# A new instruction order in the middle periods of a fused linear-attention, MLP and mixture-of-experts kernel

## The edit

The VectorE list is rewritten. In periods after the first, the kv products are issued as explicit pairs; the gate, residual and head scale of batch p-1 and p-2 come after the third scan, the first sum (`first_sum`) ahead of the third pair, and the split of the MLP's input right behind `choose`. The attention split moves from the start of a period to the end of the one before, ahead of the last MLP product. On TensorE the first sum over keys moves from before `values(coming, 0)` to behind `values(coming, 1)`, right in front of the MLP's first product (except in period 0), and the last sum over keys one MLP step earlier; there are two `keep_busy` matmuls fewer before the MLP's transposes. ScalarE issues `gate_abs`, `gate_soft` and `first_norm` before the routing norm. GpSimd waits for a pair of kv products before queries 9 and 13, has its table writes at d = 4 to 11 instead of 0 to 7, and the records have two buffers.

```diff
-        where = s1("where", [P, 2, TT], I32)
-        record = s1("record", [P, 2, TT, 4], I32)
+        where = s1("where", [P, 2, 2, TT], I32)
+        record = s1("record", [P, 2, 2, TT, 4], I32)
...
-                if b == 0 and d < HD - 2:
+                if d < HD - 2 and (b == 0 or d in (9, 13)):
...
-                if j == 2 * UNITS[b] - 1 and b + 1 < U:
-                    pool.wait_ge(recorded, 16 * 2 * T0[b + 1])
-                    pool.sem_inc(record_free, 1)
-
-            pool.sem_inc(record_free, 1)
+                    out=table_dram, out_offset=bass.IndirectOffsetOnAxis(ap=where[:, b % 2, k, t:t + 1], axis=0),
+                    in_=record[:, b % 2, k, t, :], in_offset=None).then_inc(recorded, 16)
+
+            def give_record(written):
+                pool.wait_ge(recorded, 16 * 2 * T0[written])
+                pool.sem_inc(record_free, 1)
+
             for p in range(U):
                 for d in range(HD):
                     query(p, d)
-                    if p >= 3 and d < 2 * UNITS[p - 3]:
-                        write_record(p - 3, d)
+                    if p >= 3 and 4 <= d < 4 + 2 * UNITS[p - 3]:
+                        write_record(p - 3, d - 4)
+            give_record(1)
             for b in range(U - 3, U):
+                if b == U - 1:
+                    give_record(U - 1)
...
-                keep_busy(up_ps[0][:], 5)
+                keep_busy(up_ps[0][:], 3)
...
                 if head >= 0:
                     out_proj(head)
+                if p == 0:
+                    sum_keys(0, 0)
                 if routed >= 0:
                     x3_turn(routed)
-                if p < U:
-                    sum_keys(p, 0)
                 if coming < U:
                     values(coming, 0)
                 if routed >= 0:
@@ -874,6 +877,8 @@
                     mlp_turn(head)
                 if coming < U:
                     values(coming, 1)
+                if 0 < p < U:
+                    sum_keys(p, 0)
                 for f in range(MB + 2):
                     if head >= 0:
                         mlp_step(head, f)
@@ -890,10 +895,12 @@
                         sum_keys(p, 2)
                     elif f == 4 and p + 2 < U:
                         zn_turn(p + 2)
+                    elif f == MB and p < U:
+                        keep_busy(up_ps[1][:], 3)
+                        sum_keys(p, 3)
+                        keep_busy(up_ps[1][:], 3)
                     elif f == MB + 1 and p < U:
-                        keep_busy(up_ps[0][:], 5)
-                        sum_keys(p, 3)
-                        keep_busy(up_ps[0][:], 3)
+                        keep_busy(up_ps[0][:], 2)
                         head_var(p)
...
                     queries(coming)
+                    gate_abs(coming)
+                    gate_soft(coming)
+                if head >= 0:
+                    first_norm(head)
                 if routed >= 0:
                     route_norm(routed)
-                if coming < U:
-                    gate_abs(coming)
-                    gate_soft(coming)
-                if routed >= 0:
                     route_x3(routed)
-                if head >= 0:
-                    first_norm(head)
                 if coming < U:
                     keys(coming)
...
-                if d % 2 == 1 and d + 1 < HD:
-                    key_value(b, d + 1)
-                    key_value(b, d + 2)
...
-                dve.wait_ge(record_free, b + 1)
+                late(dve, record_free, b - 1)
...
-                def step(d):
+                def step(*columns):
                     if p < U:
-                        scan(p, d)
-
-                if p > 0 and coming < U:
-                    attn_split(coming)
-                if p < U:
-                    key_value(p, 0)
-                    key_value(p, 1)
-                step(0)
+                        for d in columns:
+                            scan(p, d)
+
+                def pair(d):
+                    if p < U:
+                        key_value(p, d)
+                        key_value(p, d + 1)
+
                 if p == 0:
+                    pair(0)
+                    step(0)
                     second_start()
-                step(1)
-                if p == 0:
-                    step(2)
-                    step(3)
+                    step(1)
+                    pair(2)
+                    step(2, 3)
+                    pair(4)
                     attn_split(1)
-                if head >= 0:
-                    head_gate(head, 1)
+                    attn_stats(2)
+                    step(4, 5)
+                    pair(6)
+                    step(6)
+                    decay_log(1)
+                    mean_square(2)
+                    scales(2)
+                    step(7)
+                    pair(8)
+                    step(8, 9)
+                    pair(10)
+                    step(10)
+                    for i, (raw, w) in enumerate([(raw_1, w1), (raw_3, w3)]):
+                        dve.wait_ge(w_mlp_hi, i + 1)
+                        low_part(w, raw[:], w_mlp)
+                    head_gate(0, 0)
+                    step(11)
+                    pair(12)
+                    step(12, 13)
+                    pair(14)
+                    step(14, 15)
+                    attn_split(2)
+                    continue
+
+                pair(0)
+                step(0, 1)
+                pair(2)
+                step(2)
+                head_gate(head, 1)
                 if routed >= 0:
                     residual(routed)
+                head_scale(head)
+                step(3)
+                if routed >= 0:
                     route_stats(routed)
-                if head >= 0:
-                    head_scale(head)
                 if p + 2 < U:
                     attn_stats(p + 2)
-                if p == 0:
-                    step(4)
-                    step(5)
-                    step(6)
-                else:
-                    step(2)
                 if routed >= 0:
                     route_shift(routed)
                 if coming < U:
                     decay_log(coming)
-                if p > 0:
-                    step(3)
                 if p + 2 < U:
                     mean_square(p + 2)
-                if p > 0:
-                    step(4)
-                if head >= 0:
-                    first_sum(head)
+                first_sum(head)
+                pair(4)
+                step(4, 5)
                 if p + 2 < U:
                     scales(p + 2)
                 if routed >= 0:
                     choose(routed)
-                if p > 0:
-                    step(5)
-                if head >= 0:
-                    mlp_split(head)
-                if p > 0:
-                    step(6)
-                for f in range(MB):
-                    if head >= 0:
-                        mlp(head, f)
-                    if f == 2 and p == 0:
-                        for i, (raw, w) in enumerate([(raw_1, w1), (raw_3, w3)]):
-                            dve.wait_ge(w_mlp_hi, i + 1)
-                            low_part(w, raw[:], w_mlp)
-                    if f == 2 and p < U:
-                        head_gate(p, 0)
-                    if f == 2 and routed >= 0:
-                        place(routed)
-                    step([7, 9, 11, 12, 13, 15][f])
-                    if f == 0:
-                        step(8)
-                    elif f == 1:
-                        if routed >= 0:
-                            numbers(routed)
-                        step(10)
-                    elif f == 4:
-                        step(14)
-                    if p == U:
-                        if f == 2:
-                            expert_low(ew1, raw_e1, ew1_hi, 0, ew1_split)
-                        elif f == 4:
-                            expert_low(ew2, raw_e2, ew2_hi, 0, ew2_split)
+                mlp_split(head)
+                pair(6)
+                step(6, 7)
+                mlp(head, 0)
+                pair(8)
+                step(8)
+                mlp(head, 1)
+                step(9)
+                pair(10)
+                if routed >= 0:
+                    numbers(routed)
+                step(10)
+                mlp(head, 2)
+                if p < U:
+                    head_gate(p, 0)
+                step(11)
+                if routed >= 0:
+                    place(routed)
+                pair(12)
+                mlp(head, 3)
+                if p == U:
+                    expert_low(ew1, raw_e1, ew1_hi, 0, ew1_split)
+                step(12, 13)
+                pair(14)
+                mlp(head, 4)
+                step(14, 15)
+                if p + 2 < U:
+                    attn_split(p + 2)
+                mlp(head, 5)
+                if p == U:
+                    expert_low(ew2, raw_e2, ew2_hi, 0, ew2_split)
```

(16 more changed lines are left out.)

## What the kernel has to compute

```python
def linear_attention_block(x, ...):               # x: (4, 512, 256), 16 heads, key width 8, value width 16
    xn = rmsnorm(x, ln1_w)
    q, k, v = xn @ Wq, xn @ Wk * scaling, xn @ Wv
    gk = log_sigmoid(xn @ Wkg1 @ Wkg2 + bkg2) / 16.0
    g = xn @ Wg + bg
    def step(S, inp):                             # over the 512 tokens of a sequence
        qt, kt, vt, gt = inp
        S = S * exp(gt)[..., None] + kt[..., None] * vt[..., None, :]
        return S, einsum('bhk,bhkd->bhd', qt, S)
    o = silu(g) * normalized_per_head(scan(step, ...))
    x = x + o @ Wo
    xn2 = rmsnorm(x, ln2_w)
    return x + silu(xn2 @ W1) * (xn2 @ W3) @ W2   # hidden width 704

def moe(x, ...):                                  # 8 experts, top 2, hidden width 1024
    logits = x @ gate_w + gate_b
    ...                                           # softmax of the two best, times alpha of the expert
    for each expert: out += (gelu(x @ w1 + b1) @ w2 + b2) * weight

x = x + linear_attention_block(layernorm(x))
x = x + moe(layernorm(x))
```

## Baseline

| | |
|---|---|
| median of 3 runs | 611.45 us (608.43 to 614.26) |
| the profiled execution | 606.5 us, span 604.8 us |
| TensorE (PE) busy | 520.8 us, 86% |
| VectorE (DVE) busy | 368.7 us, 61% |
| ScalarE (ACT) busy | 288.2 us, 48% |
| GpSimd (POOL) busy | 279.0 us, 46% |
| granted TensorE clock, mean | 0.926 of full speed |
| scans of the states, VectorE | 64, 76.7 us, from 27.3 to 252.3 us |
| kv products, VectorE | 64, 65.6 us |
| query products, GpSimd | 64, 90.2 us, after 149.6 us of idle time |

### Its profile

How to read it: one execution, slowest core, us unless ns; L and a number is a source line. 1 busy time by engine, 2 the same in 40 slices (tenths; PEclk the granted TensorE clock), 3 DMA queues, 4 the chain that set the end, 5 groups by cost and what they waited for, 6 DMA issues and landing times.

```text
span 604.8 us, 9700 instructions
## 1 busy us (share of the span) xinstructions
PE 520.8 (86%) x3234; PEld 416.4 (69%) x3234; DVE 368.7 (61%) x671; ACT 288.2 (48%) x526; POOL 279.0 (46%) x248
## 2 busy tenths in 40 slices
PE   8589889998899777988975899999999978898980
PEld 3454357765575555656831599999999978798980
DVE  3699997698789869451541354336535476466351
ACT  4565366238412731175320464538545677476350
POOL 2044633342345554440605523555653576668544
PEclk9889898999898868998985899999999999899996
DMA  7693323224322410050062332334432266435231
GB/s 231 183 282 105 105 70 106 69 71 139 105 71 69 139 37 0 1 184 26 1 203 80 99 134 35 43 53 115 100 52 44 40 179 207 130 107 114 41 48 12
DMA packets 41092, 57.92 MB, mean 96 GB/s; under 512 B 6917, under 2 KB 27418, under 8 KB 40922
## 3 DMA queue, kind: packets, MB, share of 16 engines
q1 hardware_dynamic: 31770, 47.07, 24.5%
q0 software_dynamic: 9280, 10.31, 9.9%
HBM read 46.41 MB, written 12.26 MB: 97 GB/s over the span
## 4 chain that ended last, share of the span: by engine, by line
PE 31%; issue 11%; DMA 6%; POOL 4%; DVE 3%; ACT 1%; DVEq 0%; POOLq 0%; ACTq 0%
DMA out_dram<-y_out,row_out 5%; PE up_ps L367 3%; PE up_ps L368 2%; PE up_ps L369 2%; PE ring L625 2%; PE ring L367 2%; PE ring L369 2%; PE ring L368 2%; PE res_ps L369 2%; PE res_ps L368 2%; PE res_ps L367 2%; POOL routing_table L553 2%; PE mix_ps L369 2%; PE mix_ps L367 2%; PE mix_ps L368 2%
## 5 line engine op out<-in xcount | busy, mean ns | idle before, releaser
L545 POOL TENSOR_TENSOR qs<-state_all,q_sb 128x512 f32<-128x512 f32 x64 | 90.2, 1417 | 149.6 <-DVE state_all L1347 103.7
L592 POOL DMA_INDIRECT out_dram<-y_out,row_out x42 | 84.7, 2016 | 74.3 <-DVE y_out L1693 61.5
L1347 DVE TENSOR_TENSOR_SCAN state_all<-mix_ps,kv 128x512 f32<-128x512 f32 x64 | 76.7, 1208 | 0.1
L1256 ACT CAST hidT<-hid 128x1024 fp32r<-128x1024 f32 x42 | 42.1, 1052 | 68.2 <-PE res_ps L369 62.7
L1333 DVE TENSOR_TENSOR kv<-vrep,k_sb 128x512 f32<-128x512 f32 x64 | 65.6, 1063 | 4.2 <-DMA vrep<-v_rows 4.2
L579 POOL DMA_INDIRECT landing<-normed_rows,row_in x46 | 48.0, 1043 | 24.5 <-POOL row_in L576 16.2
L553 POOL DMA_INDIRECT routing_table<-record,where x32 | 36.2, 1131 | 47.0 <-DVE where L1489 39.1
L1678 DVE TENSOR_TENSOR hidT<-hid,hidT 128x1024 fp32r<-128x1024 f32 x42 | 49.6, 1221 | 12.7 <-ACT hidT L1256 12.7
L367 PE MATMUL up_ps<-xT,ew 128*128 128x256 f32 x168 | 47.8, 284 | 8.7 <-DVE xT L1664 7.1
L367 PE MATMUL ring<-ew,hidT 128*128 128x256 f32 x168 | 50.1, 298 | 2.7 <-DVE hidT L1678 2.7
L368 PE MATMUL ring<-ew,hidT 128*128 128x256 f32 x168 | 48.1, 287 | 0.0
(11 more groups left out here) (237 smaller groups left out, 1383.8 us busy)
## 6 DMA issues: line engine op xcount, KB each, us to landing
vrep<-v_rows SPq DMA_DIRECT2D x64, 256.0 KB, 3.4
raw_e<-in_L_ffn_fc_w_dram SPq DMA_DIRECT2D x16, 1024.0 KB, 5.7
xin<-in_L_attn_x_dram SPq DMA_DIRECT2D x4, 512.0 KB, 5.6
v_rows<-vT SPq DMA_DIRECT2D x8, 256.0 KB, 2.1
out_dram<-x SPq DMA_DIRECT2D x4, 512.0 KB, 3.0
normed_rows<-x SPq DMA_DIRECT2D x4, 512.0 KB, 3.4
b_bc<-in_L_ffn_fc_b_dram SPq DMA_DIRECT2D x1, 1024.0 KB, 6.0
landing<-normed_rows,row_in POOLq DMA_INDIRECT x46, 3.5
```

What stands on the lines that cost most here:

```text
L545: nc.gpsimd.tensor_tensor(qs[d % QS][:, 0:w], state(b, d), q_sb[b % 2][:, 0:w], ALU.mult).then_inc(qs_ready, 1)
L592: nc.gpsimd.indirect_dma_start(out=out_rows, out_offset=bass.IndirectOffsetOnAxis(ap=row_out[:, h:h + 1], axis=0), in_=y_out[:, h, :], in_ ...
L1256: nc.scalar.copy(hidT[0][:, fs, :], hid[:, fs, :]).then_inc(hid_hi, 1)
L1347: V.tensor_tensor_scan(state(b, d), decay_ps[:, 0:w], kv[n % 4][:, 0:w], initial, ALU.mult, ALU.add).then_inc(state_ready, 1)
```

## A guess before measuring

TensorE was taken as close to the bound, VectorE close behind. Gains of 9 us from shorter waits and 1.5 from fewer busy-keeping matmuls, less 4.5 of new waiting, net 6 us: 605.5 us, range 598 to 613.

## On the chip

Run time went down by 4.3%.

The change took the kernel from 612.86 us (median of 4, 608.43 to 614.81) to 585.01 us (583.73 to 590.09): a ratio of 0.9571, interval 0.9491 to 0.9651. The profiled execution took 583.73 us, its span is 581.8 us, 23.0 us less than the span before.

The account below looks back on a forecast made before the run.

Parts of the forecast that it names:

- two scans and the attention split ahead of the MLP's last product cost 4.5 us: About 3.8 us of VectorE work before that product, charged as 1.5 us of TensorE waiting in each of three periods.
- GpSimd's waits for kv pairs as a cost: In the slower case, these waits and the delayed last MLP product cost about 2.5 us in each of two periods.
- The way to a slower kernel: If VectorE sets the period, nothing is won at the front: 616 us; slower by over 1% had chance 0.12.
- VectorE was late for the first sum at 145.64 us: Period 2: first sum came behind a kv pair; the MLP's first product waited 2.81 us, and could start about 3 earlier.
- the front: Period up to the MLP's first product: reordered VectorE work shortens TensorE's waits, 9 us with all four periods counted.
- the move of the first sum over keys: On TensorE, it leaves the path to the transposes and fills what is left of the MLP's first-product wait; unpriced separately.
- 3.5 us in each of the third and fourth period: Gain at the front of periods 2 and 3 from shorter TensorE waits, about 3.5 us each.
- 1 us in each of the second and fifth: Gain from shorter TensorE waits in the second and fifth periods, 1 us each, part of the 9 us.
- the fewer busy-keeping matmuls: Two fewer on TensorE in a period, taken at 0.2 us each, add about 1.5 us of gain in all.

## Review

### Why the prediction was wrong

The prediction forecast a gain of 6 us and 605.5 us; the kernel took 585.01 us, outside the range of 598 to 613. The direction was right, and so was the bound as it was named: TensorE, with VectorE close behind.

**The main cause.** VectorE's list was rewritten so that most of its kv products no longer run beside GpSimd's queries and its outputs for TensorE come before work that can wait. With the new VectorE order alone the kernel took 595.51 us against 610.63, 15.1 us of the gain. The new ScalarE order carries another 8 us: with ScalarE's old order in the changed kernel it took 593.06 us against 585.01. Without the new one VectorE's early first sum waits 2.3 to 3.2 us for its input in each of three periods, and TensorE's waits for ScalarE's copy of the routing's input grow from 1.6 to 5.9 us. These two make up most of the 26 to 28 us.

**What failed: "two scans and the attention split ahead of the MLP's last product cost 4.5 us".** The prediction took VectorE's work as fixed and only moved about. It wasn't: a pair of kv products took 2.34 us right behind a scan, beside the GpSimd query that this scan releases, and 1.28 us elsewhere. All 64 took 65.6 us before and 50.9 us after. That freed 14.7 us of VectorE, and the wait of 1.27 us in front of the last product went away instead of growing. When GpSimd's odd queries were made to wait for the pair, with nothing else touched, the kernel gained 10.6 us. When 16.2 us of plain work were put back on VectorE in the changed kernel, it lost 6.1 us, though the ranges of the two overlap. The durations were in the profile: the median of one kv product was 0.68 us and the mean 1.06.

**What failed: GpSimd's waits for kv pairs as a cost.** The way to a slower kernel rested on these waits costing time. Such a wait keeps a pair alone: the kernel before with a wait at every odd query was 10.6 us faster. In the changed kernel only two queries a period have one. With the new VectorE order and no such wait the kv products took 55.9 us, in the changed kernel 50.9 us.

**What was left out: the clock.** TensorE's clock was granted at 0.91 and 0.89 behind the MLP's first product in periods 2 and 3. In period 2 TensorE was idle from 153 to 155 us, and from 157 us its products took 0.63 us instead of 0.40, the lower of its two levels (1.2 GHz).

```profile
153.00:155.00 2.00, 0.00 (x0) 0.00 (x0) 2.00 (x3) 1.51 (x2) 0.50 (x1) 1.00 0.42 131
...
157.00:159.00 2.00, 2.00 (x6) 1.55 (x5) 0.00 (x0) 1.70 (x4) 0.86 (x1) 0.50 0.40 154
```

With 14 matmuls put into the wait before that product in each of the two periods the kernel gained 5.5 us by the medians, and between 1.3 and 6.0 by the interval of its ratio. The prediction counted waits, and not the slower products behind them. The changed kernel ran these stretches at 1.00. The Trainium skill, "TensorE: Matmul & The Clock Gate", section "What's actually happening", describes the two levels as set by how busy the array has been; the trace agrees in that 0.50 was granted behind the idle stretch and 1.00 after the wait was filled. Not every such wait brought the clock down: with GpSimd's odd queries waiting for the kv pair, TensorE waited 2.54 us in the same place and ran at 1.00 behind it. And in period 3 of the kernel before the clock had fallen (to 0.50 from 209 us on) ahead of the wait, which ended at 216.21 us.

**What was left out: ScalarE.** No term of the sum named its new order. The prediction said that VectorE was late for the first sum at 145.64 us. Its input from ScalarE was late too:

```profile
142.28 2.06 ACT L1077 ACTIVATE x<-xin,small_b 128x256 f32<-128x256 f32 x4
```

With the new VectorE order alone the first sum of period 3 ran 1.18 us behind the start of this ScalarE work. By that distance, an estimate, VectorE's order could have brought the sum of period 2 forward by 2.2 us and no more.

**What failed in the reason for the front: the sum over keys.** The forecast let the move of the first sum over keys, to right in front of the MLP's first product, fill the wait there. Put back to its old place it left the time at 585.01 us, no difference. The forecast for the part of a period up to that product, "3.5 us in each of the third and fourth period" (periods 2 and 3), came to 4.9 and 1.3 us, 6.2 of the 7 us forecast. Its sum came out near, in part by luck, as neither half did. The 12.7 us saved behind the first products were the miss. Of "1 us in each of the second and fifth", the second period gave 2.2 us, and the part from the end of the fourth to the read of the table took 2.2 us more. That part took 73.8 to 77.2 us in all five kernels with the new VectorE order and 71.6 to 73.3 us in the three with the old one. TensorE's waits for the MLP's input and for that of the output projection in the fifth stayed as they were (1.75 and 1.39 us before, 1.71 and 1.30 after).

**What stays open.** The shares overlap and don't add up: fewer collisions also mean shorter waits, and shorter waits a higher clock. How the 15.1 us of the VectorE order divide between collisions and places wasn't separated further than the 10.6 us (in the old order) and 6.1 us (in the new). Both of these changed the clock or the waits as well. GpSimd's two waits, the earlier last sum over keys, the fewer busy-keeping matmuls (1.5 us in the forecast) and the double record buffers weren't run alone; together they are about 2 us by the difference of 595.51 and 593.06, within the spread of the runs.

The one trace of each kernel, read only up to the read of the table, gives smaller savings than the medians of the whole kernel, in nearly the same order. The difference lies in the experts, whose instructions no edit here touches, and in the spread of the runs. So the microseconds above tell which edits matter more surely than how much each is worth.

| kernel | saved, medians of the whole | saved up to the read of the table, one trace |
|---|---|---|
| GpSimd's odd queries wait | 10.6 | 7.3 |
| gap in front of the MLP filled | 5.5 | 3.7 |
| new VectorE order alone | 15.1 | 10.7 |
| the whole change | 25.6 | 18.4 |
| the whole, first sum over keys in its old place | 25.6 | 20.5 |
| the whole, old ScalarE order | 17.6 | 13.8 |
| the whole, with 16.2 us of extra VectorE work | 19.6 | 14.7 |

### What to carry to other kernels

Compare the median and the mean of an instruction's duration: where they differ with one shape, look in the timeline for what runs beside it, and order the lists so that a VectorE product of two SBUF inputs doesn't start together with a GpSimd product that the instruction before has just released. When an engine is brought forward, bring forward everything that feeds the same instruction, or the wait only changes its name. Price an idle gap of TensorE with the products behind it too, from the granted clock of that stretch.

### What the runs showed of the hardware that was not expected

A kv product of 512 columns took 0.66 us alone and up to 1.79 us beside a GpSimd product in the trace before. Work with one input in PSUM was not lengthened there: the 64 scans took 1.189 to 1.223 us each throughout, the MLP's products on VectorE 0.657 to 0.694 us. GpSimd's own query took 1.26 to 1.30 us, and 1.6 us beside a kv pair; so both sides lost, VectorE three times as much.

A low clock can stay in a period and cost less. Up to the first product of period 3 it was 0.81 before, 0.86 with the gap filled and 0.83 in the changed kernel; behind that product it was 0.89, 1.00 and 1.00. Before, the clock was at its lower level from about 208 to 222 us, on both sides of the first product at 216.21. With the gap filled that spell lay at about 198 to 204 us, and the product came at 215.53. What counts is which work the low clock falls on.

A wait of TensorE of 2.81 us was followed by the lower level, and one of 2.54 us in the same place of another variant was not (1.00 behind it).
